# Macaron block on one Trainium2 core: feed-forward input taken two experts at a time in the ramp

**Profiler page.** How to read it: one execution, slowest core, us unless ns; L and a number is a source line. 1 busy time by engine, 2 the same in 40 slices (tenths; PEclk the granted TensorE clock), 3 DMA queues, 4 the chain that set the end, 5 groups by cost and what they waited for, 6 DMA issues and landing times. The chain is left out here.

```text
span 2067.1 us, 47387 instructions
## 1 busy us (share of the span) xinstructions
PE 2002.2 (97%) x14400; PEld 1892.7 (92%) x14400; DVE 1641.2 (79%) x3849; ACT 1312.6 (63%) x3222; POOL 1095.0 (53%) x1072
## 2 busy tenths in 40 slices
PE   6989999999999999999999999999999999999778
PEld 6979999999999999999999999999999999998668
DVE  7877788888887878888888878788888888787675
ACT  5756666666666666666666666666666666666453
POOL 4475555655555555556555555555565555554043
PEclk9999999999999999999999999999999999999989
DMA  5752211111222111111321111113131111111053
GB/s 183 267 170 66 52 51 51 46 48 46 78 67 71 38 43 51 51 51 47 88 80 44 46 51 38 43 51 90 52 90 46 45 38 46 51 39 42 27 192 110
DMA packets 106106, 143.81 MB, mean 70 GB/s; under 512 B 10577, under 2 KB 71505, under 8 KB 105425
## 3 DMA queue, kind: packets, MB, share of 16 engines
q1 hardware_dynamic: 103248, 135.96, 22.9%
q10 hardware_dynamic: 2816, 7.34, 1.1%
HBM read 71.96 MB, written 20.97 MB: 45 GB/s over the span
## 5 line engine op out<-in xcount | busy, mean ns | idle before, releaser
L1157 ACT ACTIVATE probs<-ps_s,neg_max 128x512 f32<-128x512 f32 (+3 forms) x768 | 443.2, 586 | 248.3 <-DVE neg_max L1285 248.3
L1085 POOL TENSOR_TENSOR qk_lo<-qk_raw,qk_hi 128x512 fp32r<-128x512 f32 x256 | 327.8, 1291 | 456.9 <-ACT qk_hi L1141 456.8
L1164 ACT ACTIVATE pt_hi<-ps_s 128x512 fp32r<-128x512 f32 (+3 forms) x768 | 350.2, 495 | 323.5 <-PE ps_s L1452 320.5
L1292 DVE TENSOR_TENSOR pt_lo<-ps_s,pt_hi 128x512 fp32r<-128x512 f32 (+3 forms) x768 | 403.3, 553 | 174.0 <-ACT pt_hi L1164 168.0
L1452 PE MATMUL ps_s<-idn,probs 128*128 128x128 f32 x2304 | 339.3, 274 | 3.2 <-ACT probs L1157 3.1
L1444 PE MATMUL ps_s<-qk_hi 128*128 128x512 f32 (+3 forms) x768 | 284.5, 370 | 2.9 <-ACT v_raw L1130 1.9
L1452 PEld LDWEIGHTS ps_s<-idn,probs 128*128 128x128 f32 x2304 | 266.8, 140 | 17.6 <-ACT probs L1157 4.6
L1463 PE MATMUL ps_c<-pt_hi,v_hi 128*128 128x512 f32 (+3 forms) x768 | 264.8, 345 | 2.1 <-DVE pt_lo L1292 2.1
L1463 PE MATMUL ps_c<-pt_lo,v_hi 128*128 128x512 f32 (+3 forms) x768 | 265.9, 346 | 0.0
L1463 PE MATMUL ps_c<-pt_hi,v_lo 128*128 128x512 f32 (+3 forms) x768 | 265.1, 345 | 0.0
L1444 PE MATMUL ps_s<-qk_lo,qk_hi 128*128 128x512 f32 (+3 forms) x768 | 263.2, 343 | 0.0
(11 more groups left out here) (138 smaller groups left out, 5691.8 us busy)
## 6 DMA issues: line engine op xcount, KB each, us to landing
qk_raw<-rot SPq DMA_DIRECT2D x256, 128.0 KB, 2.3
qk_raw<-qk_raw SPq DMA_DIRECT2D x128, 128.0 KB, 2.2
raw_q<-in_L_attn_Wq_dram SPq DMA_DIRECT2D x33, 256.0 KB, 2.7
raw_k<-in_L_attn_Wk_dram SPq DMA_DIRECT2D x33, 256.0 KB, 2.5
raw_v<-in_L_attn_Wv_dram SPq DMA_DIRECT2D x32, 256.0 KB, 2.5
x<-x SPq DMA_DIRECT2D x16, 512.0 KB, 3.8
raw_o<-in_L_attn_Wo_dram SPq DMA_DIRECT2D x31, 256.0 KB, 2.7
ffn_gu_raw<-_L_ffn_gate_up_proj_dram SPq DMA_DIRECT2D x8, 512.0 KB, 7.4
```

The lines of the kernel that those rows point to most:

```text
L1085: pool.tensor_tensor(qk_lo[:, kind, h, toks], qk_raw[:, kind, h, toks], f(qk_hi[:, kind, h, toks]), ALU.subtract).then_inc(qk_lo_done, 1)
L1157: act.activation(probs[:, s % 2, P * first_block(s, c):P * first_block(s, c) + k], ps_s[score_bank(ci)][:, 0:k], ACT.Exp, bias=neg_max[:, ...
L1164: act.activation(pt_hi[i // 4][:, first_block(s, c):first_block(s, c) + k // P, P * (i % 4):P * (i % 4) + P], ps_s[score_bank(ci)][:, 0:k] ...
L1292: dve.tensor_tensor(pt_lo[i // 4][:, at[0], at[1]], ps_s[score_bank(ci)][:, 0:k].rearrange("p (j q) -> p j q", q=P), f(pt_hi[i // 4][:, at ...
```

**Starting point.**

- time, median of 3: 2067.31 us (2067.28 to 2068.54)
- profiled execution: time, span: 2068.93 us, 2067.1 us
- busy: PE 2002.2 (97%), DVE 1641.2 (79%), ACT 1312.6 (63%), POOL 1095.0 (53%)
- granted TensorE clock, whole span: 0.99
- TensorE waits, 17 to 110 us: 3.9 us in 3 times for the inner product of VectorE, 1.8 for a low part, 1.5 other
- TensorE busy, 2011 to 2050 us: 39.00 of 39.00

**Task.**

```python
def _L0_ffn_ref(x, gate_up_proj, down_proj):      # E=4 experts, I=256
    x4 = x.reshape(B, G, E, H)
    gu = jnp.einsum('bgeh,ehd->bged', x4, gate_up_proj)
    gate, up = (gu[..., :I], gu[..., I:])
    inter = jax.nn.silu(gate) * up
    out = jnp.einsum('bgei,eih->bgeh', inter, down_proj)
    return out.reshape(B, N, H)
...
x = x + 0.5 * _L0_ffn_ref(_layernorm(x), gate_up_proj, down_proj)
x = x + _L0_attn_ref(_layernorm(x), Wq, Wk, Wv, Wo)
x = x + 0.5 * _L0_ffn_ref(_layernorm(x), gate_up_proj, down_proj)
```

**Patch.**

- Input halves are two experts of all 1024 tokens in place of 512 tokens of all experts: loads, statistics, roots and normalising go by halves.
- The weights' loads are put in another order (gates first, between the input halves), each with its own signal; the identity goes through ScalarE's queue.
- In the ramp only the first half is turned before gates 0; the second half is turned between gates 0 and gates 1.
- GpSimd takes the low parts of gate-up weights 1 and 3; VectorE keeps 0 and 2.
- The turn of the next batch's first half moves in batch 0 from expert 0 to expert 1. Of batch 1, ScalarE normalises half 0 and VectorE half 1.
- ScalarE does one sigmoid of a constant at the start.

```diff
         kt, c = OUT_BANKS[j]
         return t[:, kt, CH * c:CH * c + CH].rearrange("p (q e) -> p e q", e=E)
+
+
+    def of_half(h):
+        return slice(2 * h, 2 * h + 2)
+
+    def wait_normalised(eng, n, h):
+        if n == 0:
+            eng.wait_ge(xn_done, h + 1)
+            eng.wait_ge(xn_second, h + 1)
+        elif n == 1 and h:
+            eng.wait_ge(xn_second, 3)
+        else:
+            eng.wait_ge(xn_done, 3 if n == 1 else 2 * n + h)
+
     def is_first(k):
         return k == 0
...
     def by_token(t, b):
         return t[b].rearrange("(c p e) d -> p c e d", c=NCH, e=E)
+
+    def turn_step(k, e):
+
+        if is_last(k):
+            return []
+        return [js for js, at in (((0, 1), 1 if is_first(k) else 0), ((2, 3), 2)) if e == at]
     def out_step(k):
...
         if post:
             sp.sem_inc(xnt_stored, XNT_STORED_CREDIT)
-        for c in range(NCH):
-            sp.dma_start(x_in[:, c], by_token(src, 0)[:, c]).then_inc(x_loaded[c], 16)
-        sp.dma_start(idn[:, :], ident).then_inc(id_in, 16)
+        def load_gate_up(e):
+            sp.dma_start(gu_raw[:, e], gate_up[e].rearrange("(k p) n -> p k n", p=P)).then_inc(gu_in[e], 16)
+
+        for h in range(2):
+            sp.dma_start(x_in[:, :, of_half(h)], by_token(src, 0)[:, :, of_half(h)]).then_inc(x_loaded[h], 16)
+            load_gate_up(h)
+        for h in range(2, E):
+            load_gate_up(h)
         for e in range(E):
-            sp.dma_start(gu_raw[:, e], gate_up[e].rearrange("(k p) n -> p k n", p=P)).then_inc(w_in[e], 16)
-            sp.dma_start(dn_raw[:, e], down[e].rearrange("(k p) n -> p k n", p=P)).then_inc(w_in[e], 16)
+            sp.dma_start(dn_raw[:, e], down[e].rearrange("(k p) n -> p k n", p=P)).then_inc(dn_in[e], 16)
         for e in range(E):
             load_residual(0, e)
...
                 if late:
                     root_out(E * k + e - 1, (e - 1) % E)
-        for c in range(NCH):
-            root(0, c)
+        def split_gate_up(e):
+            pool.wait_ge(gu_hi_done, e + 1)
+            pool.tensor_tensor(gu_lo[:, e], gu_raw[:, e], f(gu_hi[:, e]), ALU.subtract).then_inc(gu_lo_done[e], 1)
+
+        root(0, 0)
+        root(0, 1)
+        split_gate_up(1)
+        split_gate_up(3)
+        root(1, 0)
         split_down(0)
-        for c in range(NCH):
-            root(1, c)
         inner_low(0, 0)
+        root(1, 1)
         for e in range(1, E):
             split_down(e)
         for k in range(B):
...
             act.wait_ge(shift_done, 2 * n + c + 1)
             if used is not None:
                 act.wait_ge(xt_turned, used)
-            for e in range(E):
-                last = act.activation(xn[:, c, e], x_in[:, c, e], ACT.Identity, bias=shift_in[:, c, e:e + 1],
-                                      scale=rstd[:, c, e:e + 1])
+            for chunk in range(NCH if n else 1):
+                for e in (2 * c, 2 * c + 1):
+                    last = act.activation(xn[:, chunk, e], x_in[:, chunk, e], ACT.Identity,
+                                          bias=shift_in[:, chunk, e:e + 1], scale=rstd[:, chunk, e:e + 1])
             last.then_inc(xn_done, 1)
-        def fetch_input(b, c, n):
-
-            act.wait_ge(xn_done, n)
+        def fetch_input(b, h):
+
+            wait_normalised(act, b - 1, h)
             act.sem_inc(act_own, 1)
-            act.dma_start(x_in[:, c], by_token(src, b)[:, c]).then_inc(x_loaded[c], 16)
+            act.dma_start(x_in[:, :, of_half(h)], by_token(src, b)[:, :, of_half(h)]).then_inc(x_loaded[h], 16)
         def normalise_out(n, e):
             act.wait_ge(o_shift_done, n + 1)
...
                         ahead["qk_high"](0, 0, kind, 0, None)
                     normalise_out(n - 2, 1)
+        act.dma_start(idn[:, :], ident).then_inc(id_in, 16)
+        act.wait_ge(half_set, 1)
+        act.activation(warm[:, :], mhalf[:, 0:1], ACT.Sigmoid)
+        split_gate_up(0)
         normalise(0, 0, None)
-        split_gate_up(0)
-        fetch_input(1, 0, 1)
+        split_gate_up(1)
+        turn_in_hi(0, (0, 1))
+        fetch_input(1, 0)
+        normalise(0, 1, None)
+        split_gate_up(2)
+        fetch_input(1, 1)
+        split_gate_up(3)
+        sigmoid(0, 0)
+        turn_in_hi(0, (2, 3))
         split_down(0)
-        fetch_input(1, 1, 2)
-        turn_in_hi(0, range(4))
-        for e in range(1, E):
-            split_gate_up(e)
-        sigmoid(0, 0)
-        normalise(1, 0, 4)
         inner_high(0, 0)
-        fetch_input(2, 0, 3)
+        normalise(1, 0, 2)
+        fetch_input(2, 0)
         for e in range(1, E):
             split_down(e)
-        fetch_input(2, 1, 4)
+        fetch_input(2, 1)
         for k in range(B):
             body(k)
         if att:
...
         dve.sem_inc(inner_done, INNER_DONE_CREDIT)
         def input_stats(n, c):
-            for e in range(E):
-                last = dve.bn_stats(stats[:, c, e], x_in[:, c, e])
+            for chunk in range(NCH):
+                for e in (2 * c, 2 * c + 1):
+                    last = dve.bn_stats(stats[:, chunk, e], x_in[:, chunk, e])
             last.then_inc(stats_done, 1)
         def input_mean_var(n, c):
             dve.wait_ge(stats_done, 2 * n + c + 1)
             dve.sem_inc(dve_own, 1)
-            for e in range(E):
-                last = dve.bn_aggr(mv[:, c, e], stats[:, c, e])
+            for chunk in range(NCH):
+                for e in (2 * c, 2 * c + 1):
+                    last = dve.bn_aggr(mv[:, chunk, e], stats[:, chunk, e])
             last.then_inc(mv_done, 1)
         def input_moments(n, c):
             dve.wait_ge(mv_done, 2 * n + c + 1)
-            dve.tensor_scalar(minus_mean[:, c], mv[:, c, :, 0], -1.0, None, ALU.mult)
-            dve.tensor_scalar(var[:, c], mv[:, c, :, 1], EPS, None, ALU.add).then_inc(var_done, 1)
-
-        def normalise_second(n):
-
-            dve.wait_ge(shift_done, 2 * n + 2)
-            for e in range(E):
-                if e == E - 1:
-
-                    dve.wait_ge(xn_done, 2 * n + 1)
-                last = dve.tensor_scalar(xn[:, 1, e], x_in[:, 1, e], mv[:, 1, e, 0:1], rstd[:, 1, e:e + 1],
-                                         ALU.subtract, ALU.mult)
-            last.then_inc(xn_done, 1)
+            dve.tensor_scalar(minus_mean[:, :, of_half(c)], mv[:, :, of_half(c), 0], -1.0, None, ALU.mult)
+            dve.tensor_scalar(var[:, :, of_half(c)], mv[:, :, of_half(c), 1], EPS, None, ALU.add).then_inc(var_done, 1)
+
+        def normalise_second(n, h, chunks):
+
+            dve.wait_ge(shift_done, 2 * n + h + 1)
+            for c in chunks:
+                for e in (2 * h, 2 * h + 1):
+                    last = dve.tensor_scalar(xn[:, c, e], x_in[:, c, e], mv[:, c, e, 0:1], rstd[:, c, e:e + 1],
+                                             ALU.subtract, ALU.mult)
+            last.then_inc(xn_second, 1)
         def result_stats(n, e):
...
                     if e == out_step(k) and not is_first(k) and not is_last(k):
                         turn_out_lo(k, (2, 3))
-        for c in range(NCH):
-            dve.wait_ge(x_loaded[c], 16)
-            input_stats(0, c)
-            input_mean_var(0, c)
-            input_moments(0, c)
-        normalise_second(0)
+        def first_moments(n, h):
+            dve.wait_ge(x_loaded[h], 16 * n + 16)
+            input_stats(n, h)
+            input_mean_var(n, h)
+            if n:
+                dve.wait_ge(shift_done, h + 1)
+            input_moments(n, h)
+
+        first_moments(0, 0)
         split_gate_up(0)
-        turn_in_lo(0, range(4))
-        for c in range(NCH):
-            split_gate_up(1 + c)
-            dve.wait_ge(x_loaded[c], 32)
-            input_stats(1, c)
-            input_mean_var(1, c)
-
-            dve.wait_ge(shift_done, c + 1)
-            input_moments(1, c)
-        split_gate_up(3)
+        normalise_second(0, 0, (1,))
+        first_moments(0, 1)
+        turn_in_lo(0, (0, 1))
+        normalise_second(0, 1, (1,))
+        split_gate_up(2)
+        first_moments(1, 0)
         silu(0, 0)
         make_inner(0, 0)
-        normalise_second(1)
+        turn_in_lo(0, (2, 3))
+        first_moments(1, 1)
+        normalise_second(1, 1, range(NCH))
         for k in range(B):
             body(k)
         if att:
...
                     turn_out(k, (2, 3), None)
         pe.wait_ge(id_in, 16)
-        turn_in(0, range(4), None)
+        turn_in(0, (0, 1), None)
         for e in range(2):
-            pe.wait_ge(gu_lo_done, e + 1)
-            gate_up_of(e, e, 4)
+            pe.wait_ge(gu_lo_done[e], 1)
+            gate_up_of(e, e, 2)
+            if e == 0:
+                turn_in(0, (2, 3), None)
         for k in range(B):
             body(k)
         if att:
```

More of the change, by code:

```diff
@@ L123, in ffn_programs @@
     mhalf = small("mhalf", [P, E])
+    warm = small("warm", [P, 1])
     stats = small("stats", [P, NCH, E, 6])
@@ L145, in ffn_programs @@
     ps_y = [banks[i] for i in FFN_Y]
```

(71 more changed lines are left out.)

**After the run.** Change in run time: +0.5%.

The changed kernel takes 2078.81 us (median of 5, 2078.15 to 2080.31) against 2067.7 (5 runs, 2067.28 to 2068.54): ratio 1.005, interval 1.0039 to 1.0062. That is 11.1 us slower where 10 us faster was forecast. The profiled execution took 2078.15 us, span 2076.0. Executions of one program scatter by some us, and the clock granted over the whole span lies between 0.988 and 0.993.

The account below looks back on a forecast made before the run. VectorE's queue, not TensorE, was taken to bound the two feed-forward ramps. With the clock gain set against GpSimd's added splits, 2 x 5.2, about 10.4 us, off 2067.3 gave 2057 us, range 2051 to 2063.

Parts of the forecast that it names:

- What bounds the ramp: Feed-forward ramps: TensorE waits on VectorE's queue ahead of the first inner product; first gates some 4 to 5 us earlier.
- The sum of work taken off VectorE: Ahead of the first inner product, splits 2.46, low parts 1.38, statistics 1.33 leave VectorE: 5.2 us per ramp, earlier third gates.
- The clock: Second stage's third gates took 5.46 against 2.88, TensorE at its lower clock after idling; without idle 2.6 us more per ramp.
- The strongest other side: GpSimd's splits near twice 2.40 beside VectorE, low parts 5 us later, TensorE waits, clock falls: near 2072; chance of slower 0.05.

**Why the prediction was wrong.**

The forecast was some 10 us faster; the change made the kernel 11.1 us slower (2078.81 against 2067.7).

**The main cause is the order in which the ramp's queues reach the second expert's inner product and the next batch's turned input.** In the changed kernel's first stage the second inner product ended 3.3 us later than before (34.9 against 31.6), and TensorE waited 5.9 us for it. With the normalising of batch 1's second half and the fetch behind it moved after the third inner product, and the turn of batch 1's first half moved back before the fourth gates, and all else of the change kept, the kernel took 2065.86 us, ratio 0.9996 (0.9986 to 1.0005); below it is called the kernel with both orders mended. Each edit alone mends only a part: with only the normalising and the fetch moved (there to just after the second inner product) it took 2073.37, with only the turn moved back 2073.5. The mend does not simply undo the change: the normalising stood ahead of the second inner product in the kernel before too, and what moving it there would have given was not run.

- *What bounds the ramp: right, as far as it went.* TensorE waited for VectorE's results, not for its own work. The first gates came 3.3 us earlier in the first stage and 2.5 in the second, where 4 to 5 had been estimated; the first inner product came 3.4 us earlier (23.3 against 26.7), and the third gates 2.3.
- *The sum of work taken off VectorE: the step that failed.* The prediction added up what stands ahead of the first inner product (two splits, two low parts, one round of statistics, 5.2 us) and carried all of it to the end. The two low parts had not left the path to the third gates: they are the turned input of experts 2 and 3, so the third gates, expert 2's, waited for them and not for the inner product, and started at 24.61, 1.3 us after it. Nor had the low parts and the statistics left VectorE: they stood between the first inner product and the second, which gates the fourth gate block, with four normalisations that had been there before. From the end of the first to the end of the second it took 4.9 us before and 11.6 after. The difference of 6.7 is 1.1 for the low parts, 2.3 for the statistics, 1.4 for roots that now had to be waited for, 1.9 for slower normalising (4.21 against 2.36), summed from the starts of those rows in the first stage (the second stage has the same 4.9 and 11.6). So a gain of 3.4 became a loss of 3.3. Even with both orders mended the lead of 3.4 had shrunk to 1.3 at the sixteenth gates, and the second stage was 1.0 shorter than before: 5.2 per ramp did not reach the end in that order either.

VectorE from the first inner product to the second, the kernel before and then the changed one:

```profile
26.05 0.69 DVE L573 TENSOR_TENSOR ffn_inner<-ps_f,ffn_silu_g 128x512 f32<-128x512 f32 x1
26.65 2.36 DVE L524 TENSOR_SCALAR ffn_xn<-ffn_x_in,ffn_mv,ffn_rstd 128x256 f32<-128x256 f32 x4
...
30.91 0.69 DVE L573 TENSOR_TENSOR ffn_inner<-ps_s,ffn_silu_g 128x512 f32<-128x512 f32 x1
```
```profile
22.62 0.69 DVE L617 TENSOR_TENSOR ffn_inner<-ps_f,ffn_silu_g 128x512 f32<-128x512 f32 x1
23.23 1.28 DVE L599 TENSOR_TENSOR ffn_xt_lo<-ps_s,ffn_xt_hi 128x512 fp32r<-128x512 f32 x2
24.43 1.39 DVE L547 BATCH_NORM_STATS2 ffn_stats<-ffn_x_in 128x6 f32<-128x256 f32 x4
...
28.10 4.21 DVE L568 TENSOR_SCALAR ffn_xn<-ffn_x_in,ffn_mv,ffn_rstd 128x256 f32<-128x256 f32 x4 [1.41 <-POOL ffn_shift_in L332]
...
34.25 0.69 DVE L617 TENSOR_TENSOR ffn_inner<-ps_s,ffn_silu_g 128x512 f32<-128x512 f32 x1
```

- *Two queues share the delay.* ScalarE's fetch of batch 2's second half waits for that normalising and stands ahead of the second expert's sigmoid; ScalarE sat idle for 4.69 us before that sigmoid. The kernel before had the same order, but there it idled only 0.53 us (sigmoid at 29.55). With both moved just behind the second inner product, that product ended at 30.0 instead of 34.9; what each of the two is worth alone was not measured. The sigmoid in the changed kernel:

```profile
32.90 0.60 ACT L444 ACTIVATE ffn_sig<-ps_s 128x512 f32<-128x512 f32 x1 [4.69 <-DVE ffn_xn L568]
```

- *The moved turn was overlooked.* Batch 1's first half was turned after the late fourth gates instead of ahead of them, where TensorE now idled, and the fifth gates started 4.8 us later than before (42.9 against 38.1). With only the normalising and the fetch moved, the fifth gates of the first stage waited 4.2 us for its low part: there the two faults hide each other. In the second stage that edit alone brought the stage back to 105.0 us (105.3 before, 109.7 changed).
- *The clock: the term came to nothing.* The prediction hoped to win back the lower clock of the third gates (5.46 us in the second stage, where the fourth took 2.88). The third gates did fall to 2.89 us there, at a granted clock of 1.00. But TensorE now idled 5.9 us before the fourth, and that block took 5.44, at a granted clock of 0.51, the lower level of 1.2 GHz. The two blocks took 8.3 us together in either kernel: the slow block moved, it did not go.
- *The strongest other side: right direction, wrong mechanism.* It said that GpSimd's splits would run near twice 2.40, that its low parts would come late, and that the time would be near 2072. The splits took 2.38 and 2.37, and with both put back on VectorE the kernel took 2078.98, no different.
- *The input came later*, at 5.61 instead of 4.21, which the prediction had not priced. The weights asked for between the halves are not the reason: with both input halves asked for first it came at 5.74 and the kernel took 2077.61. Whether the half's rows (2 KB, where a chunk has 4 KB) or another part of the load causes it was not tried. The kernel with both orders mended bears the late input and is no slower than before.

What is left open: how the loss divides between the faults by time alone. By gate starts the changed kernel loses 4.6 and 4.4 us in the two stages. These 9.0 us account for the two profiled executions, whose times differ by 9.2 (2078.15 against 2068.93) and whose attention took the same (1859.1 and 1859.2); the 11.1 us between the medians include scatter between executions. Nor was the normalising moved behind the third inner product with the turn left where the change had put it, so what the turn adds to that later place was not measured.

**What to carry to other kernels.**

Work moved behind one consumer in an in-order queue stands in front of the next: follow every engine's queue to the second and third consumer before a shortened stretch is counted as a gain. When one wait is removed, ask which second wait it has hidden, and change both before the first is judged. A fetch issued from a compute engine's queue brings its wait with it.

**What the runs showed of the hardware that was not expected.**

VectorE's normalising of four 128x256 tiles took 1.37 us while GpSimd was idle (in the kernel with both orders mended, at 35.90) and 4.21 in the changed kernel, where GpSimd subtracted at the same time:

```profile
28.10 4.21 DVE L568 TENSOR_SCALAR ffn_xn<-ffn_x_in,ffn_mv,ffn_rstd 128x256 f32<-128x256 f32 x4 [1.41 <-POOL ffn_shift_in L332]
```
```profile
28.02 3.82 POOL L353 TENSOR_TENSOR ffn_dn_lo<-ffn_dn_raw,ffn_dn_hi 128x512 fp32r<-128x512 f32 x3
```

GpSimd's three subtractions kept 1.27 us each, so VectorE paid alone. Earlier in the same ramp two such tiles took 0.73 us with GpSimd idle (at 9.54) and 2.61 beside a GpSimd split of 2.38 (at 13.95). The Trainium skill, page "SBUF — State Buffer", section "SBUF: two separate sides", says that VectorE and GpSimd share a pair of ports which one instruction holds until it ends while the other blocks, where VectorE's instruction runs in a mode that uses two ports or reads two inputs from SBUF. The trace agrees with such blocking in size, 4.21 us beside GpSimd's 3.82 and 2.61 beside 2.38; which mode these instructions ran in is not shown. No run here moved GpSimd's subtractions alone, so the cause is not isolated.
